# Attention contexts turned in 32x32 blocks on VectorE instead of by TensorE products and ScalarE copies, in a fused two-layer attention and expert kernel

### What does this kernel compute?

```python
for i in range(0, S, w2):                    # w2 = 32
    start = max(0, i - w4); end = min(S, i + window_size - w4)
    attn = softmax(einsum('bqd,bkd->bqk', q[:, start:end] * scale, k[:, start:end]))
    wo = einsum('bqk,bkd->bqd', attn, v[:, start:end])
    ...
    alphas = linspace(0.0, 1.0, n)
    blended = (1 - alphas) * out[:, start:oe] + alphas * wo[:, :n]
```

### What was edited?

DVE has an instruction that turns each 32x32 block of a tensor by itself. The change uses it twice and drops steps 1, 2, 4 and 5 of the list above.

- `turn_context` (DVE) waits for the weighing and turns CT (128x512 in PSUM) in blocks straight into `turned` in SBUF. What was `f.hd` or `g1.bl` as the condition for weighing the next tile is now this turn (`s.tb`). `keep_context` and `turn_back` are gone.
- In `turned`, a block's 32 partitions are 32 tokens and the four bands of partitions are four groups of heads; the division, and in layer 1 the weighting (`weigh_windows`), read it from SBUF.
- In layer 1 the two windows are now added by DVE along the free axis: `join_windows`, a sum of 96 elements and one of 32 a partition. The blending weights are laid out anew for it (`tab` 36 columns wide instead of 12), and `weigh1` places head 4g+j, not 4j+g, in group g.
- `turn_head` (DVE) turns the 128x128 `head` in blocks into one of two `headT` buffers, which is what the projection needs. `turn_head0`, `turn_head1` and `keep_head` are gone.
- `project_out` takes bank M itself and writes tiles to its two halves in turn. The last two tiles of a sequence of layer 1 are projected in one call in step 1, so nothing is left for step 2.
- The MLP stands one step earlier throughout: statistics and POOL's root and bias in step 2, norm in 3, turn in 4, up in 5 and 6, down in 8, out in 9; the joins of the last period move from step 4 to 3.

```diff
-            def turn_back(s, b, t):
-                te.wait_ge(s.ctx, NT * b + t + 1)
-                for j in range(4):
-                    ins = te.transpose(CT[:, j * P:(j + 1) * P], ctxT[:, j * P:(j + 1) * P], ident)
-                ins.then_inc(s.tb, 1)
-            def turn_head0(b, t):
...
-                te.transpose(M[:, 0:P], head[:, :], ident).then_inc(f.ht, 1)
-            def turn_head1(b, n):
...
-                te.matmul(M[:, 0:P], blended[:, t, 0, :], ident, start=True, stop=False, skip_group_check=True)
-                te.matmul(M[:, 32:P], blended[:, t, 1, :], ident[:, 0:96], start=False, stop=False, skip_group_check=True)
-                te.matmul(M[:, 0:32], blended[:, (t + 3) % 4, 1, :], ident[:, 96:P], start=False, stop=True, skip_group_check=True).then_inc(g1.ht, 1)
-            def project_out(s, L, b, n):
-                te.wait_ge(s.hTs, NT * b + n + 1)
-                te.matmul(M[:, P:2 * P], headT[:, :], W[f"L{L}_wo"], start=True, stop=True).then_inc(s.op, 1)
+            def project_out(s, L, b, *tiles):
+                misc.take(te, s.o, NT * b + tiles[-1] + 1)
+                for n in tiles:
+                    i = NT * b + n
+                    te.wait_ge(s.hT, i + 1)
+                    te.matmul(M[:, (i % 2) * P:(i % 2 + 1) * P], headT[:, i % 2, :], W[f"L{L}_wo"], start=True, stop=True).then_inc(s.op, 1)
...
                 if u % 2 == 0 and n > 0:
-                    te.wait_ge(f.hd, n // 2)
+                    te.wait_ge(f.tb, n // 2)
...
                 if m % 2 == 0 and n > 0:
-                    te.wait_ge(g1.bl, n // 2)
+                    te.wait_ge(g1.tb, n // 2)
                 for j in range(4):
                     for g in range(4):
-                        h = 4 * j + g
+                        h = 4 * g + j
...
-                    if 0 <= b1 - 2 < B and k < 3:
-                        project_out(g1, 1, b1 - 2, 1 + k)
+                    if 0 <= b1 - 2 < B and k < 2:
+                        project_out(g1, 1, b1 - 2, *((1,), (2, 3))[k])
...
-            def keep_context(s, b, t):
...
-                nc.scalar.activation(ctxT[:, :], CT, ACT.Copy).then_inc(s.ctx, 1)
-            def keep_head(s, b, n):
...
-                nc.scalar.activation(headT[:, :], M[:, 0:P], ACT.Copy).then_inc(s.hTs, 1)
...
+            def turn_context(s, n):
+                dv.wait_ge(s.pv, 2 * n + 2)
+                nc.vector.transpose(turned[:, :], CT).then_inc(s.tb, 1)
+                dv.wait_ge(s.tb, n + 1)
+
+            def turn_head(s, n):
+                if n >= 2:
+                    dv.wait_ge(s.op, n - 1)
+                elif s is g1:
+                    dv.wait_ge(f.op, NTT)
+                nc.vector.transpose(headT[:, n % 2, :], head[:, :]).then_inc(s.hT, 1)
+
             def normalise_head(b, t):
...
+                turn_context(f, n)
+                st(nc.vector.reciprocal(wtot[:, :], blocks[:, :, 8]))
                 if n >= 1:
+                    dv.wait_ge(f.hT, n)
+                st(nc.vector.tensor_tensor(head_qje.rearrange("p q j e -> p j q e"),
...
+                turn_head(f, n)
...
+            def weigh_windows(b, t):
+                turn_context(g1, NT * b + t)
+                o = blocks[:, :, 0:18].rearrange("p c (a e) -> p c a e", a=2)
+                w_ = wtot1[:, :].rearrange("p (c a) -> p c a", a=2)
                 st(nc.vector.reciprocal(w_, o[:, :, :, 8]))
+                w8 = wtot1[:, :].rearrange("p (j k) -> p j k", j=4)
+                st(nc.vector.tensor_tensor(w8, w8, tab_w[:, t, None, :].broadcast_to([P, 4, 8]), ALU.mult))
+                st(nc.vector.tensor_tensor(blended[:, t, :, :].rearrange("p a (c e) -> p c a e", e=HD), o[:, :, :, 0:8],
+                                           w_[:, :, :, None].broadcast_to([P, H, 2, 8]), ALU.mult))
+
+            def join_windows(b, n):
+                t, i = TILES[n], NT * b + n
+                own, next_, last = (blended[:, m, a, :].rearrange("p (j q e) -> p q j e", j=4, q=4)
+                                    for m, a in ((t, 0), (t, 1), ((t + 3) % NT, 1)))
+                dv.wait_ge(*((g1.hT, i) if i >= 1 else (f.hT, NTT)))
+                st.beside(nc.vector.tensor_tensor(head_qje[:, 1:4], own[:, 1:4], next_[:, 0:3], ALU.add))
+                st(nc.vector.tensor_tensor(head_qje[:, 0], own[:, 0], last[:, 3], ALU.add))
+                turn_head(g1, i)
...
                     if 0 <= b1 - 1 < B and u in (3, 5, 7):
-                        blend(b1 - 1, u // 2 - 1)
+                        weigh_windows(b1 - 1, u // 2 - 1)
+                        if u >= 5:
+                            join_windows(b1 - 1, u // 2 - 2)
...
                     if 0 <= b1 - 2 < B and k == 0:
-                        blend(b1 - 2, 3)
+                        weigh_windows(b1 - 2, 3)
+                        join_windows(b1 - 2, 2)
+                        join_windows(b1 - 2, 3)
```

More of the change, by code:

```diff
@@ L257, in block_kernel @@
                         UNITS.append(("p1", L, p - 1 - 4 * L, k))
-                if 0 <= p - 7 < B and k in (6, 7):
-                    UNITS.append(("up", 1, p - 7, k - 6))
+                if 0 <= p - 7 < B and k in (5, 6):
+                    UNITS.append(("up", 1, p - 7, k - 5))
         PLACE = {unit: n % 2 for n, unit in enumerate(UNITS)}
@@ L481, in block_kernel @@
         TILES = (1, 2, 3, 0)
+        blocks = turned[:, :].rearrange("p (c f) -> p c f", f=32)
+        head_qje = head[:, :].rearrange("p (q j e) -> p q j e", q=4, j=4)
         def q_packed0(b):
@@ L902, in tensor_program @@
                     if 0 <= c < B:
-                        if k == 5:
+                        if k == 4:
                             mlp_turn(c)
-                        if k in (6, 7):
-                            mlp_up(c, k - 6)
-                        if k == 9:
+                        if k in (5, 6):
+                            mlp_up(c, k - 5)
+                        if k == 8:
                             mlp_down(c)
@@ L1057, in scalar_program @@
                     if 0 <= c < B:
[L1058 removed]
+                        if k == 4:
                             mlp_keep_turned(c)
[L1060 to L1075 removed]
+                        if k in (5, 6):
+                            mlp_hidden(c, k - 5)
                     if s - 1 in GROUP and GROUP[s - 1] < NG:
@@ L1306, in keep_out0 @@
                 dv.wait_ge(f.op, n + 1)
-                nc.vector.tensor_tensor(s_out[:, n * D:(n + 1) * D], M[:, P:2 * P], W["L0_bo"], ALU.add).then_inc(f.o, 1)
+                nc.vector.tensor_tensor(s_out[:, n * D:(n + 1) * D], M[:, (n % 2) * P:(n % 2 + 1) * P], W["L0_bo"], ALU.add).then_inc(f.o, 1)
             def keep_folded():
@@ L1365, in keep_out1 @@
                 i = NT * b + TILES[n]
-                nc.vector.tensor_tensor(s_out[:, i * D:(i + 1) * D], s_out[:, i * D:(i + 1) * D], M[:, P:2 * P], ALU.add).then_inc(g1.o, 1)
-                dv.wait_ge(g1.o, NT * b + n + 1)
+                nc.vector.tensor_tensor(s_out[:, i * D:(i + 1) * D], s_out[:, i * D:(i + 1) * D], M[:, (j % 2) * P:(j % 2 + 1) * P], ALU.add).then_inc(g1.o, 1)
+                dv.wait_ge(g1.o, j + 1)
                 st(nc.vector.bn_stats(mstats[:, TILES[n], :], s_out[:, i * D:(i + 1) * D]))
@@ L1435, in vector_program @@
                             split_in(n, s - PROJECT_AT[n] - 1)
-                    if 0 <= c < B - 1 and k == 10:
+                    if 0 <= c < B - 1 and k == 9:
                         mlp_out(c)
@@ L1447, in vector_program @@
                         keep_out1(b1 - 1, 0)
-                    if 0 <= b1 - 2 < B and k < 3:
-                        keep_out1(b1 - 2, 1 + k)
+                    if 0 <= b1 - 2 < B and k < 2:
+                        for n in ((1,), (2, 3))[k]:
+                            keep_out1(b1 - 2, n)
                     if s - 2 in GROUP:
@@ L1570, in gpsimd_program @@
                     s = at(p, k)
-                    if 0 <= c < B and k == 3:
+                    if 0 <= c < B and k == 2:
                         mlp_root(c)
@@ L1764, in shape_constants @@
     weight = np.tile(np.concatenate([al, 1 - al]), 2)
-    for t in range(NT):
-        for w in range(2):
-            tab[:, 4 + 2 * t + w] = weight
-    tab[0:ROT, 4], tab[ROT:32, 4] = 0.0, 1.0
-    tab[96:96 + ROT, 4 + 7], tab[96 + ROT:P, 4 + 7] = 1.0, 0.0
+    by_token = np.tile(weight[:, None, None], (1, NT, 2))
+    by_token[0:ROT, 0, 0], by_token[ROT:32, 0, 0] = 0.0, 1.0
+    by_token[96:96 + ROT, NT - 1, 1], by_token[96 + ROT:P, NT - 1, 1] = 1.0, 0.0
+    tab[:, 4:] = np.tile(by_token.reshape(4, 32, NT, 2).transpose(1, 2, 0, 3).reshape(32, -1), (4, 1))
     shl, edge = np.zeros((64, 3, P)), np.zeros((64, 2, 8, 64))
```

104 lines of the change are left out of this document (17 added, 87 removed).

### What does the profiler show before the change?

The page is one execution under the profiler, slowest core; times in us unless marked ns, Lnnn a source line. Parts: engine busy times, 40 slices in busy tenths (PEclk is TensorE's granted clock), DMA queues, the critical chain, the costliest instruction groups (busy, mean ns, idle before and its releaser), DMA issues.

```text
span 664.4 us, 16220 instructions
## 1 busy us (share of the span) xinstructions
PE 490.4 (74%) x6878; PEld 353.7 (53%) x6878; DVE 344.1 (52%) x814; ACT 236.7 (36%) x311; POOL 129.2 (19%) x156
## 2 busy tenths in 40 slices
PE   3454866887888657858787693689999699883856
PEld 2432755765656324425444472468788568751744
DVE  5724855686466736786834751256435443420036
ACT  3104411767456513432523321123612253152222
POOL 6455010100000200405131107202000200055000
PEclk9755767989887755577858656569987899785657
DMA  8771068547570353043541401655434522211002
GB/s 235 182 211 44 8 146 208 169 138 171 134 157 10 52 71 45 17 85 69 73 53 35 76 3 53 185 74 140 126 95 126 175 84 92 57 38 39 2 1 63
DMA packets 48751, 62.15 MB, mean 94 GB/s; under 512 B 9380, under 2 KB 40484, under 8 KB 48660
## 3 DMA queue, kind: packets, MB, share of 16 engines
q1 hardware_dynamic: 40184, 32.14, 23.6%
q0 software_dynamic: 8496, 28.99, 15.3%
HBM read 37.11 MB, written 8.06 MB: 68 GB/s over the span
## 4 chain that ended last, share of the span: by engine, by line
PE 58%; DVE 17%; issue 13%; ACT 6%; DMA 2%; another core or an unknown queue 1%; SPq 1%; POOL 1%; DVEq 0%; ACTq 0%
PE ps_turn L393 8%; PE ps_turn L381 6%; PE ps_proj L785 4%; PE ps_proj L660 3%; PE ps_score L768 3%; PE ps_score L803 3%; PE ps_score L740 3%; PE ps_proj L653 3%; PE ps_proj L678 2%; PE ps_proj L814 2%; DVE tsum L1245 2%; DVE gm L1242 2%; DMA qT<-xs 2%; PE ps_proj L672 1%; PE ps_proj L702 1%
## 5 line engine op out<-in xcount | busy, mean ns | idle before, releaser
L963 ACT ACTIVATE pT<-ps_score 128x1024 f32<-128x1024 f32 x64 | 65.5, 1025 | 76.3 <-PE ps_score L768 27.6
L393 PE MATMUL ps_turn<-wblock,xn 128*128 128x128 f32 x368 | 60.4, 332 | 14.3 <-ACT xn L407 13.7
L393 PEld LDWEIGHTS ps_turn<-wblock,xn 128*128 128x128 f32 x368 | 56.6, 242 | 17.0 <-ACT xn L407 16.3
L954 ACT ACTIVATE pT<-ps_score 128x1024 f32<-128x1024 f32 x32 | 32.8, 1024 | 91.0 <-PE ps_score L597 82.3
L358 POOL DMA_DIRECT2D wblock<-in_L_we x38 | 20.6, 541 | 223.6 <-issue 223.6
L381 PE MATMUL ps_turn<-xgT,wblock 128*128 128x128 f32 x368 | 53.6, 305 | 11.3 <-issue 9.9
L1242 DVE TENSOR_REDUCE gm<-ps_score 128x8 f32<-128x1024 f32 x32 | 39.1, 1220 | 42.4 <-ACT pT L954 30.7
L381 PEld LDWEIGHTS ps_turn<-xgT,wblock 128*128 128x128 f32 x368 | 50.4, 219 | 14.3 <-issue 12.3
L1335 DVE TENSOR_REDUCE gm<-ps_score 128x16 f32<-128x1024 f32 x32 | 39.1, 1221 | 18.7 <-PE ps_score L740 18.5
L785 PE MATMUL ps_proj<-pT,v 128*18 128x64 f32 x1024 | 29.1, 252 | 25.5 <-issue 20.0
L1354 DVE RECIPROCAL wtot<-ps_proj 128x32 f32<-128x32 f32 x16 | 5.7, 358 | 79.7 <-PE ps_proj L660 66.9
(11 more groups left out here) (292 smaller groups left out, 981.5 us busy)
## 6 DMA issues: line engine op xcount, KB each, us to landing
wblock<-in_L_we POOLq DMA_DIRECT2D x38, 578.0 KB, 5.4
wblock<-in_L_we SPq DMA_DIRECT2D x8, 578.0 KB
qT<-xs SPq DMA_DIRECT2D x48, 64.0 KB
q2raw<-xn SPq DMA_DIRECT2D x48, 64.0 KB
xg<-sorted_x SPq DMA_DIRECT2D x22, 128.0 KB, 3.4
sorted_y<-ys SPq DMA_DIRECT2D x22, 128.0 KB, 1.9
eq<-xs SPq DMA_DIRECT2D x36, 64.0 KB
ek<-xl SPq DMA_DIRECT2D x36, 64.0 KB
```

The lines of the kernel that those rows point to most:

```text
L393: ins = te.matmul(EX[:, n * P:(n + 1) * P], hT[:, n, c * P:(c + 1) * P], w2[:, 2 * (g % 2) + n, c * D:(c + 1) * D], start=(c == 0), stop=( ...
L954: nc.scalar.activation(th[:, n % 2, :], SLOT[PLACE["p1", 0, b, n]], ACT.Tanh, scale=0.5).then_inc(f.th, 1)
L963: nc.scalar.activation(pT[:, n % 2, :], SLOT[PLACE["p2", L, b, u]], ACT.Exp).then_inc(s.p, 1)
```

### How long did it take before?

| | us |
|---|---|
| three runs | 679.41, 671.77, 678.50 |
| median of the three | 678.50 |
| the profiled execution | 666.13 |
| its span, first to last instruction | 664.4 |
| mean granted clock of TensorE, share of full speed | 0.748 |

### Did it help?

Faster: a run takes 3.8% less time than it did.

| | before, us | after, us |
|---|---|---|
| median of the runs | 676.85 (4 runs, 671.77 to 679.41) | 646.78 (4 runs, 641.40 to 651.42) |
| the profiled execution | 666.13 | 641.40 |
| its span | 664.4 | 639.6 |
| mean granted clock of the span | 0.748 | 0.733 |

The ratio is that of the change to before, 0.9617, with a 95% interval of 0.9558 to 0.9675. The gain is 30.1 us by the medians, 25.9 us by the ratio (676.85 x 0.0383), and 24.7 us between the two profiled executions.

What follows compares the result with a forecast made beforehand. PE alone bounds 425 to 590 us; from 125 to 335 PE and VectorE wait by turns. Layer 1 23, layer 0 8, waits 6, against 4 and 1: gain 32 us off the 678.5 median, 646.5; range 624 to 670.

Steps and rivals of the forecast that it cites:

- 6 of waits: PE's waits for copies, blend and head on the way from context to output: 6 us credited of 14.9.
- Prices of the added work: VectorE's turns: 128x512 at 0.68 us, upper bound 1.22; head 0.29, upper bound 0.42; VectorE 386 us busy.
- PE's relief: Context turns 22.4, layer 1 blend 18.0, layer 0 head 4.8: 45.2 us off PE; 80% counted in layer 1, half in layer 0.
- the clock rival: 425 to 590 us: thinner PE stream granted clock 0.75 instead of 0.85, 17 us more; gain 15, 663 us; chance 0.10.
- the 3 that were charged: Layer 0: 17 us of added VectorE work, charged at the chain's DVE share of 17%, 3 us.
- a sign that it was wrong: Layer 0: idle PE released by score reductions, longer than before, listed among what would show the prediction wrong.
- VectorE's term: Layer 1: 25 us of added VectorE work, charged 1 us, with VectorE at 47% where PE is the bound.
- Where the gain would fall: Most of it in layer 1; 425 to 590 us shorter by some 18 us at an unchanged clock.
- The MLP's shift: MLP one step earlier: one new collision in period 8, its turn waiting for two ScalarE value copies, 1 us once.
- The tail: End of layer 1, last weighing to last statistics: 5.6 us instead of 9.5, 3.9 less, part of the layer 1 sum.
- The hidden case: Layer 0 gives nothing net, layer 1 half of 29 with 2 us of waits: gain about 8, 670 us; chance 0.12.
- VectorE as the bound: PE's weighing and score slots wait behind VectorE's tiles, 68 us against 60 that go: 18 slower, 697 us; chance 0.06.

Runs made afterwards that it cites:

- the run above: Changed kernel with four TensorE turns of the identity put into bank CT before each even weighing of layer 0, 15 tiles: 654.34 us, 0.9795.
- the run that should have shown it: Changed kernel with VectorE's turn of the context done twice in layer 0: 655.61 us, 0.9663 (0.9554 to 0.9772).
- the two runs with 11.4 us more: Changed kernel, layer 1: context turn done twice, 653.82 us, 0.9775; or an equal turn of x put behind the blending weights, 652.35 us, 0.9739.

### Why was the prediction right, and where only in sum?

The forecast of 32 us stands against 25 to 30 measured, and it was the likeliest case that came. That the median of 646.78 us falls on the forecast of 646.5 is luck: by the ratio the gain is 26 us, and the profiled execution took 641.4 us where 634 had been worked out. By layers the forecast was 8 - 3 = 5 us in layer 0, 23 - 1 - 1 = 21 in layer 1, and 6 of waits in both; measured were 4.4 (1.7 to 7.0) and 20.5 (±5). By its own steps:

**Prices of the added work: right.** The turn of 128x512 takes 0.709 us (0.68 was taken, from the row with the same bytes; the upper bound 1.22 is off the table), the head's 0.312 (0.29). A tile of layer 1 took 2.53 us in the tail (616.21 to 618.74 below) where 2.63 was worked out. VectorE is 380.8 us busy; 386 was named.

**PE's relief: right in work, less in the busy row.** Read start to start over the whole trace of before, without the waits inside, the groups that went held PE for 24.4, 19.2 and 5.2 us, 48.8 in all; 22.4, 18.0 and 4.8 were taken, 45.2. In the busy row 38.5 went, and PE stands at 451.9, not at the 435 that was named. That was too low by the prediction's own sum: 490.4 less 45.2 is 445. The count of 192 products less was short too, since a product with the identity has two records and a turn one: 240 went. The granted clock fell from 0.748 to 0.733: at the old clock the busy time would be some 451.9 x 0.733/0.748 = 443, an estimate, since not every part of it goes with the clock. That is the clock rival in small, in layer 0 and not, as it was put, in the dense stretch, whose clock hardly moved (0.89 to 0.87).

**Layer 0: the net came true, its parts aren't settled.** PE's time in the contexts' place counts for most or all, by the run above; the prediction counted half. That alone would be up to 16 us. The layer 0 change as a whole gave 4.4, so up to 12 us went elsewhere. Either VectorE's 17 us more cost far more than the 3 that were charged (at the 60 to 90% of layer 1 it would be 10 to 15, which closes the sum; the run that should have shown it can't tell), or the time taken off PE turned into waiting for other work. Such waits did grow: before the first score unit of a sequence on "issue" 18.4 us (14.2 before), for score reductions 6.6 (3.1 before), which the prediction had named as a sign that it was wrong, and for the packed queries 6.4 (1.4 before). In the window of layer 0 PE is 11.4 us less busy and 7.3 us longer idle. From PE's waits, changed kernel (us in total, times, longest us):

```profile
PE ps_proj L770 <- issue: 18.3, 21, 1.7
PE ps_score L753 <- issue: 9.4, 13, 1.2
...
PE ps_proj L664 <- DVE headT L1234: 7.5, 4, 3.4
PE ps_score L587 <- DVE gm L1173: 6.6, 3, 3.2
```

The prediction said that what PE waits for in layer 0 doesn't get shorter. That held: it got longer. Which of the two accounts holds, or how much of each, was not shown.

**Layer 1: the sum was right, and one of its terms too small.** PE's relief counts about as was taken (70%, uncertain by 60 points, against 80%). VectorE's 25 us were charged with 1 us; the two runs with 11.4 us more gave 7 and 10. The term that failed is "in layer 1, with VectorE at 47% where PE is the bound, 1 us". It was read off the dense stage, where the windows of those two runs show little cost as well; it was charged for all of layer 1, and in the stages beside the dense one idle time of VectorE (48% of layer 1) was no cover: its tile stands in the same chain as the weighing and the scores.

If VectorE's term was too small by 14 to 21 us and the gain of 20.5 us is still about what was forecast, another term must have been too small as well. By the rates above the relief is 29.2 x 0.7 = 20 and the charge 25 x 0.6 to 0.9 = 15 to 22, which would leave next to nothing. It is tempting to put the difference down to the hand-overs: for each tile two ScalarE copies and two turns on PE went, and with them four of the seven changes of engine from the weighing to the output (seven by the steps of the list, which the description of the kernel calls five). But the errors of the rates, worked up to the full sum, are ±20 us, as large as the difference, the cost of added work needn't equal the gain of removed work, and PE's waits on that way fell by only 7.7 us in both layers, where 6 had been credited. What the hand-overs were worth is not shown. In those waits the prediction missed two things that nearly cancel: the 4.6 us at L678, which also went, and the 7.5 us for the head turn, which it put at nothing.

**Where the gain would fall: wrong.** 425 to 590 was to be 18 us shorter. The stretch between POOL's last scatter and its first gather, nearly the same, is 5.5 us shorter (420.5 to 589.3 before, 413.2 to 576.5 after), and the windows above give the largest part to the last stage. PE at 90% was read as a bound that passes all of its relief on, PE at 65% as one that passes little. It was the last, thinner stage that gave 11.0 us. That a tile's chain lies open there, without other work beside it, fits with what the added VectorE work cost by stage; it was not tested by itself.

**The MLP's shift: right that it is no term of its own**, with a 1 us wait too small to see.

**The tail: 6.8 us, not 5.6.** It was 9.5. Timeline of the changed kernel (start us, us), for the earlier trace rows:

```profile
613.73 1.06 PE L770 MATMUL ps_proj<-pT,v 128*18 128x64 f32 x32 [0.32 <-ACT pT L931]
...
615.55 0.29 DVE L1316 TENSOR_TENSOR s_out<-s_out,ps_proj 128x128 f32<-128x128 f32 x1 [3.04 <-PE ps_proj L664]
615.88 0.29 DVE L1318 BATCH_NORM_STATS2 mstats<-s_out 128x6 f32<-128x128 f32 x1
616.21 0.72 DVE L1226 STREAM_TRANSPOSE turned<-ps_proj 128x512 f32<-128x512 f32 x1
...
618.43 0.31 DVE L1234 STREAM_TRANSPOSE headT<-head 128x128 f32<-128x128 f32 x1
...
618.88 1.45 PE L664 MATMUL ps_proj<-third,headT 128*128 128x128 f32 x4 [3.37 <-DVE headT L1234]
...
621.34 0.29 DVE L1318 BATCH_NORM_STATS2 mstats<-s_out 128x6 f32<-128x128 f32 x1
```

The bank is ready at 614.79, the turn starts at 616.21. In VectorE's order another tile's output addition stands ahead, and that waits for its projection on PE until 615.55. The prediction started its sum at the turn and left out what stands before it on the engine: 1.4 us. Here PE also waits 3.37 us at L664, the longest of the four waits that make up the 7.5.

**The rivals.** The hidden case (8 us) fell with the result. VectorE as the bound fell too, though its mechanism, VectorE's tile in PE's chain, is real in layer 1 at some 0.6 to 0.9 of its length. Its sum was wrong: it set VectorE's whole tiles, 68 us, against the 60 us that go, but 26 of the 68 were there before. The work added is 42 us as worked out and 36.7 as measured, below the 60 even if all of it showed. The clock rival fell with the dense stretch's 0.87.

### What carries over to other kernels?

When work moves from a fuller engine to an emptier one inside one chain, the emptier engine's share of the span is no measure of the cost: in this kernel's second layer, added VectorE time came through at some 60 to 90% with the engine half idle, and by the traces in the stages where PE wasn't full. What a hand-over less is worth was not measured; the way to measure it would be to take out one copy and one turn at a time. Before such a sum is written, look at which stages have a chain without other work beside it, and at what stands ahead of the moved instruction in its new engine's order.

### What did the runs show of the hardware?

**PE's instructions come slowly while POOL issues 16 indirect DMAs in a row.** Timelines of the changed kernel, POOL and PE (start us, us [idle before]):

```profile
393.07 1.05 POOL L1459 DMA_INDIRECT sorted_x<-xn,pos  x1 [21.29 <-DVE pos L1109]
...
405.90 0.97 POOL L1459 DMA_INDIRECT sorted_x<-xn,pos  x1 [0.30 <-issue]
```

```profile
404.43 0.42 PE L770 MATMUL ps_proj<-pT,v 128*18 128x64 f32 x4 [1.03 <-issue]
405.84 0.27 PE L770 MATMUL ps_proj<-pT,v 128*18 128x64 f32 x1 [0.99 <-issue]
406.55 0.41 PE L770 MATMUL ps_proj<-pT,v 128*18 128x64 f32 x3 [0.44 <-issue]
408.64 0.37 PE L770 MATMUL ps_proj<-pT,v 128*18 128x64 f32 x3 [1.68 <-issue]
```

POOL issues 16 of them in 20 us (393.07 to 413.24). In that time PE gets one to five products at a time, with no semaphore to wait for that the profile shows, and from 393 to 416 us it stands still for 14.4 us. In the tail above, with no such DMA, a group of 32 of these products takes 1.06 us. It happens again with the 16 gathers at 576.5, and in the trace before at both places, where it shows as the 10.6 us at 415.06, ahead of L785. The "issue" in the earlier trace rows, which the prediction called "no engine's work", is this: 10.6 us in the one stretch and 9.3 in the other. The change didn't touch it; in its two stretches (393 to 416 and 576 to 598 us) PE is idle for 27.7 us. That the two go together is seen in every trace of this case; that one causes the other wasn't tried.

**The block turn costs the same from either memory.** 128x512 of 32-bit floats took 0.709 us from PSUM and 0.711 us from SBUF (the turn of x that was added in layer 1, 16 of them).
